# Attention and an NF4 feed-forward layer on one core: probabilities and values transposed by VectorE and a DMA through memory

## The diff under test

TensorE no longer transposes the probabilities (four per slot) or the values (four per step). VectorE transposes the 32x32 blocks inside each 128x512 tile, SyncE writes the tile to memory in one DMA and reads it back in four, which put the blocks in their places. The probabilities stay in `probs` with four buffers in place of `masked_s` and three; the banks of `ps_p` join `ps_r`, so that projections and outputs have four. The order in a step of TensorE changes with it. The NF4 chunks are numbered through: two in each of the first 30 steps, the last 24 in four pairs of the feed-forward part. ScalarE instead of GpSimd rounds `h`.

```diff
+NF_STEPS = STEPS - 2
+NF_ATT = NF_STEPS * NF_PER_STEP
+NF_PAIRS = 4
+LAND = 3
...
+            def turn_read(i, c, j):
+                name, count = written(i, c, j)
+                sp.wait_ge(sem(name), count)
...
+                source = turn_dram[c % 2, j].rearrange("(b i) (k x) -> k i b x", b=4, k=4)
+                for k in range(4):
+                    sp.dma_start(land[32 * k:32 * k + 32].rearrange("p (b x) -> p b x", b=4), source[k]
+                                 ).then_inc(sem(done), 16)
+            def step(i, c, load=None, ahead=True, nf=True, nf_before=True):
+                if nf:
+                    load_codes(i, c, 0)
+                    load_codes(i, c, 1)
+                turn_write(i, c, 0)
+                turn_write(i, c, 1)
+                turn_read(i, c, 0)
+                turn_write(i, c, 2)
+                turn_read(i, c, 1)
+                turn_write(i, c, 3)
+                turn_read(i, c, 2)
+                if ahead:
+                    turn_write(i, c, 4)
+                    turn_read(i, c, 4)
+                turn_read(i, c, 3)
+                if load is not None:
+                    load()
+                for m in range(2):
+                    if nf_before:
+                        nf_store(i, c, m - 2)
                     if nf:
+                        load_scales(i, c, m)
...
# GpSimd, second step of an iteration
                 normalise(i, c + 1, 0)
+                if nf:
+                    split_qkv(i, it + 1, 2, 3)
                 normalise(i, c + 1, 1)
...
# ScalarE
-                copy(pT_hi[:, j % 2], ps_p[j % 2][:].rearrange("p (b q) -> p b q", b=2)
-                     ).then_inc(sem("pT_rounded"), 1)
+                copy(pT_hi[:, j % 2], pT_lo[:, j % LAND].bitcast(F32)).then_inc(sem("pT_rounded"), 1)
...
# VectorE
+                def turn(j):
+                    dve.wait_ge(sem("normalised"), times(i, c, 4, j + 1))
...
+                    dve.transpose(turned_out(j % 2), probs[:, j].rearrange("p t k -> p (t k)")
+                                  ).then_inc(sem("p_turned"), 1)
...
                 recip(1)
+                turn(0)
                 if not first:
                     residual(i, c - 1, 3)
+                turn(1)
                 softmax(3)
                 recip(2)
+                turn(2)
+                chunk(0, nf_least)
+                recip(3)
+                turn(3)
+                if ahead:
+                    turn_v(i, c + 1)
                 point("keys")
-                chunk(0, nf_least)
+                chunk(0, nf_halves, nf_scaled)
                 pT(0)
                 pT(1)
...
# TensorE
-                def probs_T(j):
-                    pe.wait_ge(sem("normalised"), times(i, c, 4, j + 1))
...
-                    for t in range(4):
-                        last = pe.transpose(ps_p[j % 2][:, t * P:t * P + P], probs[:, j % 3, t, :], ident[:])
-                    last.then_inc(sem("pT_ready"), 1)
...
                     values_of(i, c + 1)
                     keys_of(i, c + 1)
                 point("keys")
-                probs_T(0)
-                probs_T(1)
                 if ahead:
                     query(i, c + 1, 0)
                 point("query0")
-                values(0)
-                probs_T(2)
                 if ahead:
                     query(i, c + 1, 1)
+                values(0)
                 point("query1")
-                values(1)
-                probs_T(3)
                 if ahead:
                     query(i, c + 1, 2)
+                values(1)
                 point("query2")
+                if ahead:
+                    query(i, c + 1, 3)
                 values(2)
+                point("query3")
                 outputs(i, c, 0)
+                values(3)
                 point("out0")
-                values(3)
-                if ahead:
-                    value_tiles(i, c + 1)
-                    query(i, c + 1, 3)
-                point("query3")
                 outputs(i, c, 1)
```

More of the change, by code:

```diff
@@ L71, in times, with v_bank, q_bank, o_bank @@
     return const if i is None else i * (2 * per) + const
+def v_bank(c):
+    return 2 * (c % 2)
+def q_bank(c, h):
+    return (h + 2 + 2 * (c % 2)) % 4
+def o_bank(c, k):
+    return (k + 2 * (c % 2)) % 4
 def of_pair(i, p, per, off):
@@ L104, in build @@
         wf_raw = w_raw[:].rearrange("p (t m d) -> p t m d", t=2, m=3)
[L107 to L112, removed]
+        nf_q = sb(ctx, "nf_q", [P, 2, CH], I32)
+        nf_am = sb(ctx, "nf_am", [P, 2, CH])
+        nf_line = sb(ctx, "nf_line", [P, 2, 8, CH])
+        qkv_hi = sb(ctx, "qkv_hi", [P, QKV_COLS], F32R)
+        qkv_lo = sb(ctx, "qkv_lo", [P, QKV_COLS], F32R)
+        wf_hi, wf_lo = (w[:].rearrange("p (t m d) -> p t m d", t=2, m=3) for w in (qkv_hi, qkv_lo))
         with ExitStack() as att:
@@ L147, in build, with banks, turned_out, written @@
             h_full = sb(ffn, "h_full", [P, 2, STEP])
-        def bank_pair(name):
-            return [ctx.enter_context(nc.psum_tensor(f"{name}{k}", [P, STEP], F32)) for k in range(2)]
-        ps_r, ps_s, ps_p, ps_o = (bank_pair(n) for n in ("ps_r", "ps_s", "ps_p", "ps_o"))
+        def banks(name, n):
+            return [ctx.enter_context(nc.psum_tensor(f"{name}{k}", [P, STEP], F32)) for k in range(n)]
+        ps_r, ps_s, ps_o = banks("ps_r", 4), banks("ps_s", 2), banks("ps_o", 2)
+        ps_p = ps_r[2:]
+        def turned_out(b):
+            return turned[:, b].rearrange("p (k t i) -> p t k i", k=4, t=4)
+        def written(i, c, j):
+            if j in (1, 3):
+                return "turned1_written", times(i, c, 32, 16 if j == 1 else 32)
+            return "turned0_written", times(i, c, 48, {0: 32, 2: 48, 4: 64}[j])
+        def landed(i, c, j):
+            return f"p_landed{j % LAND}", (times(i, c, 128, 128 if j else 64) if j % LAND == 0
+                                           else times(i, c, 64, 64))
         def o_slot(oT, j):
@@ new lines, in load_codes, with load_scales @@
+            def load_codes(i, c, m):
+                n = nf_at(i, c, m)
+                if i is not None or c or m >= 2:
+                    sp.wait_ge(sem("nf_lines_done"), times(i, c, NF_PER_STEP, m - 1))
+                    waits_end(i)
+                sp.dma_start(nf_q[:, m % 2, :], codes[n].rearrange("o p c -> (o p) c")
+                             ).then_inc(sem(f"codes_loaded{m % 2}"), 16)
+            def load_scales(i, c, m):
+                n = nf_at(i, c, m)
+                if i is not None or c or m >= 2:
+                    sp.wait_ge(sem("nf_dequantised"), times(i, c, NF_PER_STEP, m - 1))
+                    waits_end(i)
@@ L244, in _, with iteration @@
+            def iteration(i, it, next_g, **kw):
+                more = next_g is not None
+                step(i, 2 * it, (lambda: load_qkv(i, it + 1, next_g)) if more else None, **kw)
+                step(i, 2 * it + 1, (lambda: load_wo(i, it + 1, next_g)) if more else None)
             for t in range(4):
@@ L250, in _, with of_ffn @@
             load_x(8, 16)
-            nf_load(None, 0, 0)
-            nf_load(None, 0, 1)
+            sp.wait_ge(sem("v_copied"), 1)
+            sp.dma_start(turn_dram[1, 4], turned[:, 0]).then_inc(sem("turned0_written"), 16)
+            turn_read(None, -1, 4)
             load_wo(None, 0, 0)
-            iteration(None, 0, 1, True, True, stored=False)
+            iteration(None, 0, 1, nf_before=False)
             with sp.Fori(0, N_KV - 2) as i:
[L256 to L265, removed]
+                iteration(i, 1, group(i, 2))
+            iteration(None, N_KV - 1, 0)
+            with sp.Fori(0, N_KV - 1) as i:
+                iteration(i, N_KV, group(i, 1))
+            step(None, STEPS - 2, nf=False)
+            step(None, STEPS - 1, ahead=False, nf=False, nf_before=False)
+            def of_ffn(f, n):
+                f(None, 0, n)
+            for n in range(NF_ATT, NF_ATT + 2):
+                of_ffn(load_codes, n)
+                of_ffn(load_scales, n)
             sp.wait_ge(sem("wo_split"), 4 * ITS)
@@ L271, in _ @@
                     sp.wait_ge(sem("down_split"), i * 2)
-                sp.dma_start(wf_raw, w_ffn[2 * i:2 * i + 2].rearrange(
-                    "t p (m d) -> p t m d", m=3)).then_inc(sem("wf_loaded"), 16)
+                for k in range(2):
+                    sp.wait_ge(sem(f"nf_stored{k}"), 16 * NF_OF_TILE * (i + 1))
+                sp.dma_start(wf_raw.rearrange("p t m d -> p (t m d)").rearrange("p (n c) -> p n c", c=CH),
+                             w_ffn[2 * NF_OF_TILE * i:2 * NF_OF_TILE * (i + 1)].rearrange("n p c -> p n c")
+                             ).then_inc(sem("wf_loaded"), 16)
+                if 2 <= i <= NF_PAIRS + 1:
+                    for n in range(NF_ATT + NF_PER_PAIR * (i - 2), NF_ATT + NF_PER_PAIR * (i - 1)):
+                        if n + 2 < NF_CHUNKS:
+                            of_ffn(load_codes, n + 2)
```

(132 more changed lines are left out.)

281 lines of the change are left out of this document (125 added, 156 removed).

## The program it belongs to

```python
x = x + attention(layernorm(x))      # x: 2 x 1024 x 512, f32; 32 query heads, 8 key/value heads of 128
    # s = q @ k.T / sqrt(128); key j is seen by query i if j <= i and i - j < 64
    # p = softmax(s); o = p @ v; attention = o.reshape(...) @ wo.T
x = x + ffn(layernorm(x))            # h = silu(x @ Wg.T) * (x @ Wu.T); ffn = h @ Wd.T, 1792 wide
    # Wg, Wu, Wd = NF4_CODE[q] * absmax, one absmax for every 64 weights
```

## The kernel as it stood

| What | Before |
|---|---|
| Median of the runs | 1655.14 us |
| Profiled execution, its own time | 1652.99 us |
| Its span in the profile | 1651.2 us |
| TensorE busy in the span | 1639.0 us (99%) |
| VectorE, ScalarE, GpSimd busy in the span | 1026.0, 635.0, 897.2 us |
| VectorE busy in the attention's stretch 260 to 700 us | 339.30 of 440.00 us |
| TensorE busy in the same stretch | 440.00 of 440.00 us |
| Scores of one step and of the next start at | 718.16 and 754.15 us |
| Share of TensorE in the chain that ended last | 97% |

### Profiler output for the unedited kernel

One profiled execution on the slowest core, in us unless ns is written; L12 is line 12 of the kernel. 1 busy time (PEld: TensorE's weight loads), 2 busy tenths in 40 slices (PEclk: granted clock), 3 DMA queues, 4 the chain that ended last, 5 costly groups with the idle time before them and its releaser, 6 DMA issues.

```text
span 1651.2 us, 26863 instructions
## 1 busy us (share of the span) xinstructions
PE 1639.0 (99%) x8504; PEld 1397.3 (85%) x8504; DVE 1026.0 (62%) x1832; ACT 635.0 (38%) x1791; POOL 897.2 (54%) x1290
## 2 busy tenths in 40 slices
PE   9999999999999999999999999999999999999999
PEld 8888888888888888888888888888788888888887
DVE  5787777777777878877777777634842423323334
ACT  3554445555544554544455554444510010000000
POOL 4766666676666667676666766422433434434431
PEclk9999999999999999999999999999999999999999
DMA  5222322222332222223232223211101011011002
GB/s 191 70 67 92 105 84 88 67 78 67 100 99 87 82 68 79 68 86 107 79 96 67 78 67 91 89 46 53 39 1 39 0 38 39 0 38 38 0 0 102
DMA packets 58000, 110.74 MB, mean 67 GB/s; under 512 B 7392, under 2 KB 41696, under 8 KB 53856
## 3 DMA queue, kind: packets, MB, share of 16 engines
q1 hardware_dynamic: 48736, 94.40, 17.0%
q10 hardware_dynamic: 9216, 15.73, 4.0%
HBM read 79.17 MB, written 15.20 MB: 57 GB/s over the span
## 4 chain that ended last, share of the span: by engine, by line
PE 97%; DVE 1%; POOL 1%; issue 1%; ACT 0%; POOLq 0%; DVEq 0%
PE ps_r L1008 53%; PE ps_o L1008 13%; PE ps_p L1008 9%; PE ps_s L1008 9%; PE ps_s L1133 7%; PE ps_p L1147 3%; PE ps_p L1085 1%; POOL hT_hi L435 1%; PE ps_p L1208 1%; PE ps_s L1023 1%; DVE resid L965 0%; DVE h_full L951 0%; PE ps_r L1023 0%; DVE xn L702 0%; DVE masked_s L780 0%
## 5 line engine op out<-in xcount | busy, mean ns | idle before, releaser
L1008 PE MATMUL ps_r<-xnT_hi,qkv_hi 128*128 128x512 f32 x768 | 312.9, 407 | 0.3 <-DVE xnT_lo L708 0.3
L1008 PE MATMUL ps_r<-xnT_hi,qkv_lo 128*128 128x512 f32 x768 | 300.4, 391 | 0.0
L1008 PE MATMUL ps_r<-xnT_lo,qkv_hi 128*128 128x512 f32 x768 | 300.1, 391 | 0.0
L377 POOL TENSOR_TENSOR probs<-probs,rsum 128x512 f32<-128x512 f32 x128 | 135.5, 1062 | 210.7 <-DVE rsum L794 210.5
L557 ACT ACTIVATE probs<-masked_s,negmax 128x128 f32<-128x128 f32 x512 | 199.0, 394 | 90.9 <-DVE negmax L786 90.8
L435 POOL TENSOR_SCALAR hT_hi<-h_full 128x512 fp32r<-128x512 f32 x56 | 95.1, 1699 | 211.6 <-DVE h_full L951 211.6
L1008 PE MATMUL ps_r<-wo_hi,oT_hi 128*128 128x512 f32 x512 | 205.1, 401 | 0.0
L1008 PE MATMUL ps_r<-wo_lo,oT_hi 128*128 128x512 f32 x512 | 199.9, 390 | 0.0
L1008 PE MATMUL ps_r<-wo_hi,oT_lo 128*128 128x512 f32 x512 | 199.5, 390 | 0.0
L362 POOL TENSOR_SCALAR nf_line<-nf_line 128x256 f32<-128x256 f32 x420 | 181.9, 433 | 26.3
L663 ACT ACTIVATE silu_g<-ps_s 128x512 f32<-128x512 f32 x56 | 33.5, 598 | 398.9 <-PE ps_s L1008 398.9
(11 more groups left out here) (97 smaller groups left out, 3633.7 us busy)
## 6 DMA issues: line engine op xcount, KB each, us to landing
w_raw<-w_qkv_dram SPq DMA_DIRECT2D x15, 1536.0 KB, 6.5
w_raw<-w_o_dram SPq DMA_DIRECT2D x16, 1024.0 KB, 4.9
vshift<-vtile ACTq DMA_DIRECT2D x48, 256.0 KB, 3.4
nf_q<-codes_dram SPq DMA_DIRECT2D x84, 128.0 KB, 2.1
nf_am<-absmax_dram SPq DMA_DIRECT2D x168, 64.0 KB, 2.5
w_ffn_dram<-nf_line SPq DMA_DIRECT2D x84, 128.0 KB, 1.8
w_raw<-w_ffn_dram SPq DMA_DIRECT2D x7, 1536.0 KB, 6.2
out_dram<-resid SPq DMA_DIRECT2D x16, 256.0 KB, 2.0
```

The source lines that it names most:

```text
L377: pool.tensor_tensor(p, p, rsum[:, j, :, None].broadcast_to([P, 4, P]), ALU.mult).then_inc(sem("normalised"), 1)
L1008: last = pe.matmul(ps, s, m, start=(a == 0), stop=(a == n - 1))
```

## Expected

TensorE was taken to bound the attention, so what it loses counts in full. 1655 less 70 for transposes, plus 32 for waits and 8 for the last step, gave 1625 us, between 1588 and 1672.

## Measured

Change in run time: +4.4%.

The changed kernel takes 1728.68 us in the median (1725.75 to 1731.1), against 1655.51 us of the kernel before in the same runs. The ratio is 1.0444 (95% interval 1.0432 to 1.0457): 73 us slower. The profiled execution took 1731.1 us by its own time, with a span of 1729.2 us.

The account below looks back on a forecast made before the run.

Parts of the forecast that it names:

- What TensorE saves: Attention on TensorE: removing 640 transposes, 0.44 us per group of four, saves 70 us, or 2.2 us of a 36.0 us step.
- The way through memory: Attention, probabilities to values: write about 2 us, read about 3.4, some 8 us with issues; four projections (11 us) stand between.
- the sum without new waits: Whole kernel: the time before less what the removed transposes cost on TensorE, with no wait added, 1585 us.
- The last step: Last attention step: no projections there to hide the transfers through memory, 8 us more.
- The waits in a step: Attention steps: VectorE waits for GpSimd's normalisation, 1.5 us in every second step and 0.5 in the others, 32 us.
- The half chunk on VectorE: Attention, start of values: slot 0's low part comes about when TensorE wants it; the first slots were expected to fit.
- The way to the other side: Attention: VectorE's queue, its transposes slower than 0.69 us, delays every slot, 3 us a step, about 1689 us; slower: chance 0.21.
- The feed-forward part: Feed-forward part: moved chunks and the rounding of h count as nothing, since VectorE has room there.

## Looking back

### Why the prediction was wrong

It forecast 1625 us, faster than before; the kernel takes 1728.68 us, 73 us slower. The sum was 1655 less 70 for the transposes, and more 32 for new waits in the steps and 8 for the last step; the feed-forward part was put at nothing. By the spans of the profiled executions the same terms measure 1651.2 - 69 + 131 + 7 + 9 = 1729 us. Nearly the whole miss is the term for the waits.

**What TensorE saves: right.** I took 70 us from the distance between starts, 0.44 us for four transposes. With the NF4 chunks (the pieces of the feed-forward weights that GpSimd and VectorE make) left out under the attention, a step takes 33.7 us where it took 36.0 before, and the 31 steps 1045.2 us where they took 1114.6: 69 us less.

**The way through memory: right for its duration, not for its place in a queue.** I held it to be hidden by the four projections, but for 8 us in the last step. Without those chunks the kernel takes 1592.23 us with all writes and reads in place, and the sum without new waits was 1585. A read lands in 2.0 us and not in the 3.4 that I took. But the reads fill SyncE's queue, and the chunk's store has to wait its turn behind them, which the sum left out. The last step grew by 7 us in the changed kernel (40.2 against 33.0), as I said, but that this is the way through memory isn't shown: TensorE's longest wait there, 5.56 us, ends with a tile that VectorE normalises for the feed-forward part, behind its last transpose.

**The waits in a step: the step that failed.** I counted 1.5 us in every second step and 0.5 us in the others, 32 us in all. They are 131 us: 1176.3 us for the 31 steps, and 1045.2 us with the NF4 chunks under the attention left out (1728.68 and 1592.23 us for the whole kernel). I had seen that GpSimd's chunks and split stand ahead of the normalisation, but counted it as a delay that each step absorbs anew, and didn't follow what sets the start of GpSimd's lines. In the changed kernel it is a ring. TensorE's first values of a step release SyncE's last read of probabilities; behind it in SyncE's queue stand the 1.5 MB weight load and then the store of the chunk; the store lands after 6.34 us (741.98 to about 748.3); only then can GpSimd compute the lines of two chunks, 10 us, up to 5 us into the next step; behind them in its queue come the weight split and the normalisation, and from these the next first values. A delay comes back to its own start and isn't absorbed.

**The main cause** is this ring with its two places of order. With the chunk's store issued ahead of the weight load, and nothing else changed, the kernel took 1667.83 us, 61 us less. With also the second half of the chunk behind the low parts of the first two slots on VectorE, it took 1623.24 us. Together they are 105 of the 136 us by which the kernel with the chunks is slower than without. The order on VectorE alone brought 20 us (1708.33 us), because TensorE then waited for GpSimd's split instead (28.1 us in all). Of the other 31 us, 22 lie in the 31 steps (1067.5 against 1045.2 us) and go with the chunks. They were not taken apart; in the chain of the kernel with both edits the step's second store still stands behind the weight load and lands at 829.42 us, 4.51 us behind its issue. The rest is mostly the feed-forward part, which isn't the same work without the first chunks.

**The half chunk on VectorE: seen too small.** I had slot 0's low part come about when TensorE wants it. It came 3.92 us late in the step whose first values started at 737.55 us, because four operations of a chunk stood ahead of it, and three of them took 1.43, 1.48 and 1.37 us while GpSimd's split of weights ran. Holding the split back made them 0.4 us again, and that alone gave only 6 us (1722.61 us): the step took 34.7 us and the next one 43.5, together what they took before, since GpSimd's lines still started within 0.6 us of their old place. In a ring it doesn't help to speed up what is only sometimes on it.

**The way to the other side: right side, wrong cause.** I named VectorE's transposes, if slower than 0.69 us, and put the time at 1689 us. They take 0.71 us, which is next to nothing more. VectorE's queue was late for the chunk that stands in it and for the normalisation on GpSimd that it waits on.

**The clock: not in the prediction, and mostly not a cost of its own.** On TensorE the 131 us show as 80.3 us of waits for slots and, for most of the rest, as matmuls at the lower clock behind these waits: the mean granted clock is 0.967, which over the span is 57 us. But with transposes of the identity put into TensorE's wait the clock rose to 0.991 and the kernel took 1715.55 us, only 13 us less.

**The feed-forward part: 9 us too small.** I counted nothing for 24 chunks and the rounding of `h` there, since VectorE has room. It takes 476.9 instead of 468.2 us. What costs these 9 us was not tried.

### What to carry to other kernels

When work is taken off the busiest engine, ask what that engine's time was hiding: list for every other engine what must have ended before its first operation of a round, and follow it back to the round before. If the path returns to its start, add it up; a ring longer than the new round sets the time, and single delays on it don't get absorbed. New transfers count in this too: they may be hidden in time and still hold back what stands behind them in a queue. A small store that frees a buffer belongs in front of a large load in the same queue. A gain in one step with an equal loss in the next, or an engine 94% busy that has 30% of the chain, are the marks of such a ring.

### What the runs showed of the hardware

- A 128 KB store issued 0.64 us behind a 1.5 MB load in the same queue landed after 6.3 us, with a median of 2.2 us for all such stores; issued ahead of it, GpSimd went on after 2.0 us.
- VectorE's operations with two inputs in SBUF took 1.37 to 1.48 us beside GpSimd's two-input split (1.34 us each, 5.35 for four), and 0.38 to 0.42 us when the split was held back. The split then slowed operations of the next chunk instead (1.50 and 1.51 us). The Trainium skill ("SBUF — State Buffer", section "SBUF: two separate sides") says that such operations and GpSimd's take turns at a shared pair of ports, each for a whole instruction. By that rule, the trace agrees: each of the slowed operations lasts about one of GpSimd's.
- Behind most of TensorE's waits of 2.0 to 4.5 us its matmuls came 0.43 us apart instead of 0.23, for 2.7 to 5.7 us; from 738 to 744 us, behind a wait of 3.92 us, the mean granted clock was 0.53. Behind four others, of 2.27 to 3.12 us, it stayed at 1.00. Most of this cost no time, since the ring set the pace.
- The Trainium skill ("Perfetto Trace Analysis", section "Identifying the Most-Contended Engine") says that the busy share of TensorE's matmuls is no good measure of how close a kernel is to its limit, since pipelined instructions look smaller in the trace than they are. No run here tests that reason. The trace shows another way in which the busy time misleads: the same 7864 matmuls fill 1622.4 us in the changed kernel and 1568.1 us in the run without the chunks, since at the lower clock they last longer.
